# A four-layer attention and scan kernel: the work behind the self-attention in four blocks of 64 tokens, three of them beside the scan's steps

### What does this kernel compute?

```python
x = L0(x, ctx)            # quantised self-attention, quantised cross-attention, GEGLU
def L1(h, context):       # RMS norms
    h = h + attention(rmsnorm(h), rmsnorm(h))          # "sa": 16 heads
    h = h + attention(rmsnorm(h), context)             # "ca": 16 heads, 77 context rows
    return h + silu(hn @ w_gate) * (hn @ w_up) @ w_down   # "swiglu", hn = rmsnorm(h), 1024 wide
def L2(x, context, probs):
    x = x + mha(layernorm(x), layernorm(context))      # "mh": 8 heads; norm "lnq"
    U = (layernorm(x) @ W_in.T + b_in) @ Bmat          # "drive"; norm "lnu"
    def step(s, u_t):                                  # 64 numbers per sequence
        s = silu(s @ A.T) + u_t
        return (s, s)
    _, states = lax.scan(step, zeros, U.transpose(1, 0, 2))   # 256 tokens, one after another
    return x + states @ Cmat + (probs.mean(axis=1) @ W_prog.T + b_prog)
def L3(x, context):       # cross-attention whose softmax runs over the tokens, then a layer norm
    ...
```

### What was edited?

CA, swiglu, MH and the drive of the scan no longer run per sequence but per block: block s holds tokens 64s to 64s+63 of both sequences, 128 rows in all, copied there by DMA (`move`) and by the last step of the self-attention. No block's work begins before the self-attention of both sequences has ended. Cross-attention CA is kept ahead of the scan for all four blocks (ScalarE's exponential table is left for the silu table once, at `silu_table`). Block 0 runs to its drive, then the scan begins; swiglu, MH and drive of blocks 1 to 3 lie between the steps. For them the silu is taken directly, the exponential of MH is made from a tanh on ScalarE and three VectorE operations (add, reciprocal, affine), and most matmuls are cut in pieces of one 32-column group set each. The scan, its drive and layer 3 are in one plan now. `following` says when the next step (or silu) is due; another task of that engine that would end over `PATIENCE` behind it is placed behind the step, one that overlaps less is placed ahead of it.

```diff
+BLOCKS = 4
+BT = TOKENS // BLOCKS
+STEPS = TOKENS - 1
...
+BESIDE = 192
+PATIENCE = 0.3
...
+            following = self.following(ready, free, soonest)
             for t in ready:
                 start, spans = choose(self.fills[t], max(free[t[0]], soonest[t]))
+                if start is not None and t[0] in following and t[1] not in ("step", "silu"):
+                    when, length = following[t[0]]
+                    if start + self.us[t] > when + PATIENCE and start > passed[t[0]] + 0.03:
+                        start = max(start, when + length)
+                if start is not None and t[0] == "tensor" and t[1] == "step":
...
+                    columns = int((start - max(free["tensor"], when) - 0.08) / 0.0533) * 32
+                    filled[t] = bank, holder[bank] and holder[bank][0], max(min(columns, BESIDE), 0), start
...
+    def following(self, ready, free, soonest):
+        for t in ready:
+            if t[1] in ("step", "silu") and t[3]:
+                when = max(free[t[0]], soonest[t])
+                if t[1] == "step":
+                    return {"tensor": (when, 0.1), "scalar": (when + 0.1 - 0.05 + HOP, 0.17)}
+                return {"scalar": (when, 0.17), "tensor": (when + 0.17 + HOP, 0.1)}
+        return {}
...
+    def gated(s, h):
...
+            if s:
+                f = None
+                ahead = ("scalar", "silu_table", None, 0, 0) if s > 1 else ("tensor", "b_scores_t", MH, -1, 0)
+                for piece in range(8):
+                    f = work.add("tensor", "b_hidden", "swiglu", (m, piece), s, 0.25, *([f] if f else [h, ahead]), fills=() if f else fills)
+                for i in range(2):
+                    f = work.add("scalar", "b_hidden", "swiglu", (m, i), s, 0.33, f, old, ("scalar", "silu_table", None, 0, 0))
+                used.append(work.add("vector", "b_hidden", "swiglu", m, s, 0.45, f))
...
+            y = work.pieces("b_down", "swiglu", s, 0.45, MT, *used, fills=fills)
...
+    for s in range(BLOCKS):
+        x = block_out(SA, s, None, *sa_outputs)
+        x = cross(s, block_norm("ca_n", s, x)[0])
+        x = gated(s, block_norm("mlp_n", s, x)[0])
+        x = mixed(s, *block_norm("lnq", s, x))
+        h, biased[s] = block_norm("lnu", s, x)
...
+        work.add("tensor", "preload", None, s, 0, 0.25, u, None if s else ("vector", "means", None, 0, 0),
+                 fills=[(("z", s), 1, ("scalar", "silu", None, min(BT * (s + 1), STEPS) - 1, 0))])
...
+    work.add("scalar", "silu_table", None, 0, 0, 0.2, *[("scalar", "b_exps", CA, i, s) for i in range(2) for s in range(BLOCKS)],
+             *[("scalar", "b_exps", MH, i, 0) for i in range(2)])
...
+    for n in range(1, STEPS):
+        s, first = divmod(n, BT)
+        g = work.add("tensor", "step", None, n, 0, 0.1, g, None if first else ("tensor", "preload", None, s, 0), lag=-0.05)
+        g = work.add("scalar", "silu", None, n, 0, 0.17, g)
...
+                    def b_powers(a, part, s):
...
+                        eng.tensor_scalar(e, e, 1.0, None, ALU.add).then_inc(*powers.next((part, s, "sum")))
+                        eng.wait_ge(*powers.at((part, s, "sum")))
+                        eng.reciprocal(e, e).then_inc(*powers.next((part, s, "inverse")))
+                        eng.wait_ge(*powers.at((part, s, "inverse")))
+                        eng.tensor_scalar(e, e, 2.0, -1.0, ALU.mult, ALU.add).then_inc(*powers.next((part, s)))
```

More of the change, by code:

```diff
@@ L68 @@
[L68 to L77, removed]
+    "clock lag None": -1.17, "clock load x": -1.58, "clock weights a2": 1.42, "clock weights ca": -2.01,
@@ L149, in kind_of @@
 def kind_of(task):
-    engine, kind, a, _, _ = task
-    return f"{engine} {kind} {a if a is None or isinstance(a, str) else a.name}"
+    engine, kind, a, _, p = task
+    late = " late" if kind[0:2] == "b_" and p else ""
+    return f"{engine} {kind} {a if a is None or isinstance(a, str) else a.name}{late}"
 class Plan:
@@ L159, in __init__, with pieces @@
         self.us, self.after, self.fills, self.lag, self.later = {}, {}, {}, {}, {}
+        self.beside = {}
     def add(self, engine, kind, what, part, p, us, *after, fills=(), lag=0.0):
         task = (engine, kind, what, part, p)
-        us = max(us - self.trim.get(engine, 0.0), 0.1) if us else us
+        us = max(us - self.trim.get(engine, 0.0), 0.1) if us and kind not in ("step", "silu") else us
         self.us[task], self.after[task], self.fills[task] = us, [t for t in after if t], fills
-        self.lag[task] = DRAIN if engine == "tensor" else lag
+        self.lag[task] = lag if kind == "step" else DRAIN if engine == "tensor" else lag
+        return task
+    def pieces(self, kind, what, p, us, count, *after, fills=()):
+        task = None
+        for piece in range(count):
+            task = self.add("tensor", kind, what, piece, p, us, *(after if task is None else [task]), fills=fills if task is None else ())
         return task
@@ L247, in order @@
             order[t[0]].append(t[1:])
+            if t[1] in ("step", "silu"):
+                passed[t[0]] = end[t]
             for f in followers[t]:
@@ L350, in quantised, with soft @@
         return out(a, p, bias, *o)
[L353 to L361, removed]
+    def soft(a, p, hT):
+        q = project(a, p, hT, "scalar", "queries", 1.25)
+        k = project(a, p, hT, "scalar", "keys", 1.5)
+        v = project(a, p, hT, "scalar", "values", 0.9)
         weighed, o = {}, []
@@ new lines, in block_norm @@
+    def block_norm(name, s, x):
+        rms = NORMS[name][1] is None
+        early = not s or name == "ca_n"
+        engine = "scalar" if early else "vector"
+        if rms:
+            q = work.add(engine, "b_squares", name, 0, s, 0.7 if early else 0.8, x)
+            if early:
+                q = work.add("vector", "b_moments", name, 0, s, 0.2, q)
+        else:
+            q = work.add("vector", "b_moments", name, 0, s, 0.85, x)
+        q = work.add("pool", "b_rstd", name, 0, s, 0.7, q)
+        q = work.add(engine if rms else "vector", "b_normalise", name, 0, s, 0.5, q)
+        bias = work.add("pool", "b_bias", name, 0, s, 0.8, q) if name in RESIDUAL_BIAS else None
+        fills = [((name, "b", s), 1, (engine, "b_norm", name, 0, s))]
+        if early:
+            q = work.add("tensor", "b_norm", name, -1, s, 0.45, q, fills=fills)
+        else:
+            q = work.pieces("b_norm", name, s, 0.27, KT, q, fills=fills)
+        return work.add(engine, "b_norm", name, 0, s, 0.72 if early else 0.55, q), bias
@@ new lines, in plan @@
+    start, ended = ("scalar", "silu", None, 0, 0), g
+    m3 = work.pieces("compose3", None, 0, 0.25, KT * KT, start, fills=[(("m3",), 1, ("vector", "m3", None, 0, 0))])
+    m3 = work.add("vector", "m3", None, 0, 0, 0.45, m3)
+    ready3 = []
+    for b in range(BATCH):
+        kv = work.pieces("kv", None, b, 0.23, 2 * KT * KT, start, fills=[(("kv", b), 1, ("vector", "kv", None, 0, b))])
+        ready3.append(work.add("vector", "kv", None, 0, b, 1.2, kv))
+    turned, biased3 = {}, {}
+    for s in range(BLOCKS):
+        t = work.pieces("turn3", None, s, 0.27, KT, biased[s], start, fills=[(("t3", s), 1, ("vector", "turn3", None, 0, s))])
+        biased3[s] = work.add("pool", "bias3", None, 0, s, 0.8, t)
+        turned[s] = work.add("vector", "turn3", None, 0, s, 0.45, t)
@@ new lines, in plan @@
+    state, q = {}, None
+    for s in range(BLOCKS):
+        last = ("scalar", "silu", None, min(BT * (s + 1) - 2, STEPS - 1), 0)
+        state[s] = work.add("pool" if s < BLOCKS - 1 else "vector", "state", None, s, 0, 0.5 if s < BLOCKS - 1 else 0.27, last,
+                            ("vector", "means", None, 0, 0))
+    for s in range(BLOCKS):
+        for piece in range(KT * KT):
+            q = work.add("tensor", "residual3", None, (s, piece), 0, 0.25, turned[s], q, ("tensor", "preload", None, BLOCKS - 1, 0),
+                         fills=[] if q else [(("q3", ft), 1, ("scalar", "queries3", None, (1, ft), 0)) for ft in range(KT)])
@@ new lines, in plan @@
+    y = {}
+    for b in range(BATCH):
+        y[b] = None
+        for tt in range(TT):
+            for a in range(2):
+                y[b] = work.add("tensor", "residual_out", None, (tt, a), b, 0.45, biased3[2 * tt + a], y[b],
+                                ("tensor", "preload", None, BLOCKS - 1, 0),
+                                fills=[] if y[b] else [(("y3", b), 1, ("vector", "centre3", None, TT - 1, b))])
+    done, evacuated = q, []
+    for s in range(BLOCKS):
+        done = work.add("tensor", "queries3", None, s, 0, 0.52, state[s], done, m3, *evacuated)
+        if s == BLOCKS - 2:
+            evacuated = [work.add("vector", "queries3", None, (0, ft), 0, 0.55, done) for ft in range(KT)]
@@ L469, in plan3 @@
+    q3 = [work.add("scalar", "queries3", None, (1, ft), 0, 0.35, done) for ft in range(KT)] + evacuated
```

(89 more changed lines are left out.)

1272 lines of the change are left out of this document (807 added, 465 removed).

### Where does the old version spend its time?

The page is one execution under the profiler, slowest core; times in us unless marked ns, Lnnn a source line. Parts: engine busy times, 40 slices in busy tenths (PEclk is TensorE's granted clock), DMA queues, the critical chain, the costliest instruction groups (busy, mean ns, idle before and its releaser), DMA issues.

```text
span 497.6 us, 13238 instructions; the slowest of 8 cores (485.7 to 497.6 us)
## 1 busy us (share of the span) xinstructions
PE 434.6 (87%) x5756; PEld 296.4 (60%) x5756; DVE 229.5 (46%) x517; ACT 211.5 (43%) x672; POOL 73.5 (15%) x112
## 2 busy tenths in 40 slices
PE   0989577578999999898899998799899999999995
PEld 0867355456788876655678886557744444444543
DVE  0599988988741364656764343841000000000535
ACT  1377735445642409475543104143233333333760
POOL 4533223334410000000000021221000000000001
PEclk9997757878999999999999999999999999999857
DMA  6999300000000000000000000000000000000001
GB/s 169 321 338 317 100 0 1 2 0 1 1 1 1 1 1 0 1 2 3 1 0 2 1 0 1 1 3 5 4 4 3 4 3 3 4 3 3 2 0 44
DMA packets 4058, 16.81 MB, mean 34 GB/s; under 512 B 902, under 2 KB 2336, under 8 KB 2976
## 3 DMA queue, kind: packets, MB, share of 16 engines
q1 hardware_dynamic: 3856, 14.91, 9.2%
q10 hardware_dynamic: 144, 1.05, 0.7%
HBM read 15.43 MB, written 0.52 MB: 32 GB/s over the span
## 4 chain that ended last, share of the span: by engine, by line
PE 59%; DVE 19%; issue 12%; ACT 5%; POOL 2%; DMA 1%; SPq 1%; DVEq 0%; POOLq 0%
PE psum L1280 26%; PE psum L1015 5%; PE psum L1203 4%; PE psum L1024 3%; DVE nmax L1556 3%; PE psum L1216 3%; PE psum L1127 3%; PE psum L813 3%; PE psum L1102 2%; PE psum L1179 2%; DVE turned_late L1666 2%; PE psum L1090 2%; PE psum L1407 1%; DMA a_pad<-in_AT 1%; PE psum L1396 1%
## 5 line engine op out<-in xcount | busy, mean ns | idle before, releaser
L1280 PE MATMUL psum<-w_l 128*32 128x192 f32 (+2 forms) x2040 | 119.7, 311 | 1.2 <-issue 1.2
L2018 ACT ACTIVATE scanned<-psum 64x2 f32<-64x2 f32 x255 | 42.6, 167 | 88.3 <-PE psum L1280 86.9
L1280 PEld LDWEIGHTS psum<-scanned,a_pad 128*32 128x32 f32 x1016 | 37.0, 108 | 62.9 <-ACT scanned L2018 59.5
L1280 PE MATMUL psum<-scanned,a_pad 128*32 128x2 f32 x1016 | 59.0, 181 | 0.5 <-issue 0.4
L1203 PE MATMUL psum<-hT,w_l 128*128 128x256 f32 x256 | 58.5, 382 | 0.0
L1203 PEld LDWEIGHTS psum<-hT,w_l 128*128 128x128 f32 x256 | 47.1, 190 | 8.8 <-issue 2.2
L1280 PEld LDWEIGHTS psum<-w_l 128*32 128x32 f32 x2040 | 49.9, 110 | 2.1 <-issue 2.0
L1739 DVE TENSOR_TENSOR state<-scanned 128x256 f32<-128x256 f32 x1 | 0.4, 426 | 107.4 <-ACT scanned L2018 107.4
L1102 PE MATMUL psum<-ident,work 128*128 128x128 f32 (+1 forms) x192 | 31.2, 320 | 13.8 <-DVE work L1656 5.5
L903 POOL TENSOR_TENSOR rstd<-ms,half 128x2 f32<-128x2 f32 (+1 forms) x18 | 12.7, 709 | 189.5 <-DVE ms L1469 108.1
L1935 ACT ACTIVATE work<-psum,nbias,qs 128x256 f32<-128x256 f32 x64 | 35.2, 575 | 12.1 <-DVE nbias L1559 12.1
(11 more groups left out here) (195 smaller groups left out, 658.7 us busy)
## 6 DMA issues: line engine op xcount, KB each, us to landing
w_l<-in_w_l SPq DMA_DIRECT2D x2, 3072.0 KB, 27.0
w_l<-in_w_l SPq DMA_DIRECT2D x4, 1024.0 KB, 18.7
w_l<-in_w_l ACTq DMA_DIRECT2D x1, 1024.0 KB, 8.0
w<-in_w_l SPq DMA_DIRECT2D x1, 1024.0 KB, 38.1
rows<-in_rows SPq DMA_DIRECT2D x1, 768.0 KB, 7.8
x_res<-in_x SPq DMA_DIRECT2D x2, 256.0 KB, 8.8
out<-work SPq DMA_DIRECT2D x4, 128.0 KB, 1.9
rows<-in_rows SPq DMA_DIRECT2D x1, 384.0 KB, 38.3
```

Of the source, the lines that this page charges most:

```text
L1280: mm = eng.matmul(out[cut], weights[:, cut], moving, start=start, stop=stop, skip_group_check=True)
L2018: eng.activation(G[0:STATE, :, n + 1], z[0:STATE, n, :], ACT.Silu) \
```

### How long did it take before?

| what | before |
|---|---|
| time, median of 3 runs | 496.91 us (496.37 to 498.3) |
| span of the profiled execution, slowest core (core 2) | 497.6 us |
| spans of the eight cores | 485.7 to 497.6 us |
| busy, share of the span: PE, PEld, DVE, ACT, POOL | 87%, 60%, 46%, 43%, 15% |
| 250 to 300 us: busy PE, DVE, ACT; granted clock | 49.38, 23.59, 12.20 of 50 us; 1.00 |
| 360 to 380 us (in the scan): busy PE, DVE, ACT; granted clock | 19.79, 0.00, 6.53 of 20 us; 1.00 |
| 460 to 480 us (behind the scan): busy PE, DVE, ACT; granted clock | 18.80, 8.76, 13.79 of 20 us; 0.71 |

### Did it help?

Change in run time: -4.9%.

The changed kernel took 474.42 us (median of 4, 470.56 to 489.04), the kernel before 497.61 us beside it. The ratio is 0.951 (95% interval 0.941 to 0.960). It goes by the fast executions, of the changed kernel 470.56 and 471.08 us and of the kernel before 496.37 to 498.3 us; in the profiled one of 477.77 us cores 4 and 5 ran at a lower clock ahead of the scan, so I read cores 0 and 2. By those executions about 26 us are gone from the time of the slowest core.

What follows compares the result with a forecast made beforehand. Bounds: a nearly full TensorE stretch before the scan, then the serial scan. Start near 299 us, scan of 156 us to 455 us, plus 36.5 us of tail gave 491 us, taken as 486 because some delays coincide; range 468 to 501 us.

Steps and rivals of the forecast that it cites:

- The main cause of the gain: Ahead of the scan: three quarters of swiglu and MH leave that stretch; scan starts near 299 us, 30 us sooner.
- Two terms in it: Ahead of the scan: self-attention's end some 9 us earlier, at 234 us, and block 0's chain of 65 us behind it.
- my 65: Block 0's chain before the scan: 65 us, from 16 half-size swiglu matmul groups, exponentials at about 1 us, and stage hops.
- the price of sharing the scan: In the scan: work of three blocks beside the steps lengthens it from 129.6 us to 156 us, ending at 455 us.
- 15 us for TensorE pieces: In the scan: delay from TensorE pieces overlapping a due step, with uncut groups of 0.9 to 1.5 us; 15 us.
- 7 us for ScalarE's: In the scan: delay from 48 ScalarE pieces of about 0.3 us, where an idle of 0.33 us holds one; 7 us.
- 4 us of waiting for block 1: In the scan at step 64: some 4 us of waiting, as block 1's chain is longer than 32 us.
- the early queries: Tail behind the scan: they save about 2 us, leaving 36.5 us of 38.4 us.
- The way to the other side: In the scan: a piece ahead of a late-input step stops it, block 1 20 us late; scan 175, kernel 508 us; slower 0.17.

### Why was the prediction right in direction and wrong in size?

I forecast 486 us, 11 us faster; the kernel became about 26 us faster by its fastest executions (470.6 and 471.1 us after 496.4 to 498.3), and 22.9 us in a later pair of profiled ones (497.6 and 474.7 us).

**The main cause of the gain was forecast rightly.** The later stages of three of four blocks (swiglu, the cross-attention MH, and the drive, which makes the scan's inputs) no longer stand on the way to the scan; most of them run beside its steps, where ScalarE was idle for 0.33 us of every 0.50. On one core the stretch from the self-attention's end to the first silu fell from 101.2 to 71.4 us and the scan grew from 127.7 to 138.2 us. With the same blocks all put ahead of the scan the kernel took 567.3 us; on its fastest core that stretch was 158.3 us (71.2 us on the same core of the changed kernel) and the scan 127.6 us (137.7): 87 us of work, at most 7 of them an effect of a lower clock by my estimate, are hidden for 10 us of scan. I had the first silu 30 us sooner, and it came 29.8 us sooner on the core that I had read.

**Two terms in it cancelled.** I put the self-attention's end at 243.3 us before and 234 us after. The line at 243.3 us was the residual of the first sequence's cross-attention, of which only the start, and not the whole, lay inside the other sequence's self-attention. The self-attention really ended at 228.4 us and moved by a little over 1 us. From there block 0 and the cross-attention of all blocks took 72.6 us, not my 65. That the start of the scan came out right was luck: its two parts did not.

**The step that failed is the price of sharing the scan.** Beside the scan's steps the engines now do the later stages of blocks 1 to 3, and I charged 15 us for TensorE pieces that overlap a due step, 7 us for ScalarE's and 4 us of waiting for block 1: 26 us. The scan grew by 8.8 us on the core that I had read and by 10.5 us on another, to 12.0 us above 254 undisturbed steps of 0.497 us.
- The 35 intervals of that core with one of ScalarE's pieces in them hold 1.8 us over their steps, TensorE's delays in them included. A piece takes 0.27 us and the idle time is 0.33: it fits, if it is placed there. I had priced it as if it came at any moment, and had 48 pieces where 40 lie in the scan.
- Block 1 came in time: no interval at step 64 is over 0.62 us on either core. Its swiglu is done ahead of the scan, in gaps of block 0's chain, and not between the steps, as I had described the change: on the core that I had read ScalarE took the eight gates of block 1 at 284.4 us, 15 us ahead of the first silu. My 4 us were not there.
- What is left of the 12.0 us is some 10 us on TensorE, where I had 15, and 5.4 of it are the six matmul groups of MH that are not cut in pieces (the scores, and the products with the values, of each block). About as much, 5.1 us on one core, is time in which TensorE stood idle ahead of a late step: for 1.0 us it waited for VectorE, for the rest the profile names no releaser, and the cause is open. The two overlap in part.
- With those groups cut in six pieces each they cost 2.0 us, and yet the scan stayed at 138.4 us, because the scan then waited 5.0 us for the next block at steps 64, 128 and 192. With VectorE's reciprocals of that chain left out and the engines' orders made anew these waits were gone and the scan was 133.0 to 134.8 us, with TensorE's and ScalarE's load as before; with the reciprocals left out and the old order it stayed at 139.3 us. So up to half of the price isn't load, but two limits of about the same height: uncut groups, and a block's chain that has little more than the 32 us of 64 steps. I had summed delays. These runs fit a scan that has the larger of the two, since time lost at one step is time won for the block behind it; that reason is argued, and no run separates it from the effect of the new order itself.

**The tail was mis-sized, since I read one core.** I forecast a saving of 2 us by the early queries. On cores whose clock stayed at its upper level the tail went from 30.4 to 30.2 us: next to nothing. On the core that was profiled as the slowest it went from 38.6 to 30.3 us, since there TensorE's granted clock was 0.50 from 470 to 488 us. I had the row with 0.71 for 460 to 480 us, and did not ask whether the other cores had it. In two profiles the kernel before had two and three of eight cores with a tail of 36.9 to 38.6 us; in two of the changed kernel the clock fell on one and on six of eight cores, but it cost some 2.5 us. As the metric is the slowest core, some 5 of the 26 us come from there by my estimate: 26 less the 21.0 us of a core whose clock did not fall. What makes the fall shorter or absent in the changed kernel was not tried. On the cores read TensorE was busy for 5.82 of 6 us behind the scan where the old one had 3.16 of 4 us just ahead of the fall; but a core of the old kernel with 2.28 of 3 us at that point of its tail kept its clock at 1.00, so that this is the reason is not shown.

**The way to the other side did not open.** I feared that a piece placed ahead of a step would stop the scan when its input is late. It happens in small: in the changed kernel TensorE, with a piece placed ahead of step 121, stood idle for 0.42 us until VectorE had its input, and the interval was 0.90 us; no interval of any core is over 2.5 us in two profiles. Nor did block 1 come 20 us late. Its lateness shows when the allowance to overlap a due step by 0.3 us is taken away: the interval before step 64 was then 3.02 us on one core. The allowance is itself worth 2 to 4 us of scan; tasks put off delay their block. (My own terms give 299 + 175 + 36.5 = 510.5 us for this way, not the 508 that I wrote.)

### What carries over to other kernels?

- A serial recurrence with idle engines can hide far more than its gaps suggest, if tasks are cut to the gap and placed in it: here 80 to 87 us for 10 us. It pays although the form that makes it possible is dearer by itself (158 us against 101 us from the end of the self-attention to the first step).
- Price the sharing by two limits, the uncut tasks and the chain of the next block against the steps that it has; here relieving the first showed the second. A chain that is made shorter helps only if the engines' orders are made anew.
- Before a stretch of the slowest core goes into a sum, read the same stretch of another core: 8 us of 38 were that core's clock.

### What did the runs show of the hardware that was not expected?

- 32-column pieces overlap one another well. In the scan the matmuls of the MH denominators (L1621, 77 rows by 32 columns of weights) have a mean of 273 ns each, and eight of them stand in the timeline as one group of 0.43 us. The Trainium skill says in "TensorEngine Tiling (Array Packing)", section "Key Properties", that different tiles can load weights and multiply in parallel; the trace agrees.
- The fall of TensorE's clock behind the scan differs between cores that run the same program. At the same point of the tail, 7 to 8 us behind the last silu, TensorE of core 0 of the kernel before was busy for 2.28 of 3 us (from 463 us on) and of core 2 for 3.16 of 4 us (from 466 us on), shares of 0.76 and 0.79. Core 0 kept its clock at 1.00; core 2 fell to 0.50.
- A VectorE reciprocal of 77x128 numbers takes 949 ns, the affine operations on the same tile 218 and 223 ns.
